# Attention projections: two half-width float32 matmuls in place of three float32r passes

## The edit

The weights and the transposed input are kept as they arrive, in float32. Each matmul group of three float32r passes becomes two float32 matmuls with the same moving operand, one with the first 64 columns of the stationary operand and one with the last 64, written to the upper and the lower 64 partitions. The splits on ScalarE, VectorE and GpSimd go. The weights are loaded straight to their place. The next tile's input lands in a buffer of its own and ScalarE copies it where it rounded it before.

```diff
-        w_hi = [sb(f"w_hi{i}", [P, DC, D], F32R) for i in range(4)]
-        w_lo = [sb(f"w_lo{i}", [P, DC, D], F32R) for i in range(4)]
+        wt = [sb(f"wt{i}", [P, DC, D]) for i in range(4)]
+        xT_next = sb("xT_next", [P, DC, TOK])
         xT = sb("xT", [P, DC, TOK])
-        xT_hi = sb("xT_hi", [P, DC, TOK], F32R)
-        xT_lo = sb("xT_lo", [P, DC, TOK], F32R)
...
-                    sp.dma_start(staged(i), wT_d[w][:, first:end, :]).then_inc(w_in[i], 16)
+                    sp.dma_start(wt[which][:, first:end, :], wT_d[which][:, first:end, :]).then_inc(w_in[i], 16)
...
-                    pool.tensor_tensor(xT_lo[:, :, :], xT[:, :, :], xT_hi[:, :, :].bitcast(F32),
-                                       ALU.subtract).then_inc(xT_ready, 1)
...
-                    act.activation(xT_hi[:, :, :], xT[:, :, :], ACT.Copy).then_inc(xThi_ready, 1)
+                    act.activation(xT[:, :, :], xT_next[:, :, :], ACT.Copy).then_inc(xT_ready, 1)
...
-                def high_piece(i):
-                    act.wait_ge(w_in[i], 16)
-                    act.activation(split_of(w_hi, i), staged(i), ACT.Copy).then_inc(w_hi_ready, 1)
...
-                    act.activation(oT_hi[:, :, :], o_bank(p).rearrange("p (c t) -> p c t", c=DC), ACT.Copy)\
-                       .then_inc(oThi_ready, 1)
+                    act.activation(oT_sb[:, :, :], o_bank(p).rearrange("p (c t) -> p c t", c=DC), ACT.Copy)\
+                       .then_inc(oT_ready, 1)
...
-                for i in range(len(pieces)):
-                    dve.wait_ge(w_hi_ready, i + 1)
-                    dve.tensor_tensor(split_of(w_lo, i), staged(i), split_of(w_hi, i).bitcast(F32),
-                                      ALU.subtract).then_inc(w_ready, 1)
...
-                def oT(t, p):
-                    dve.wait_ge(oThi_ready, 2 * t + p + 1)
-                    dve.tensor_tensor(oT_lo[:, :, :], o_bank(p).rearrange("p (c t) -> p c t", c=DC),
-                                      oT_hi[:, :, :].bitcast(F32), ALU.subtract).then_inc(oT_ready, 1)
...
-                def three(out, stat_hi, stat_lo, mov_hi, mov_lo, c, n=DC):
-
-                    parts = [(stat_hi, mov_hi), (stat_hi, mov_lo), (stat_lo, mov_hi)]
-                    for k, (a, b) in enumerate(parts):
-                        ins = pe.matmul(out, a, b, start=(c == 0 and k == 0), stop=(c == n - 1 and k == 2))
+                def product(out, stat, mov, c):
+
+                    for m in range(2):
+                        rows = slice(L * m, L * m + L)
+                        ins = pe.matmul(out[rows, :], stat[:, rows], mov, start=(c == 0), stop=(c == DC - 1))
                     return ins
...
-                            ins = three(bank[:, TOK * half:TOK * half + TOK], w_hi[w][:, cc, fs], w_lo[w][:, cc, fs],
-                                        xT_hi[:, cc, :], xT_lo[:, cc, :], cc)
+                            ins = product(bank[:, TOK * half:TOK * half + TOK], wt[which][:, cc, P * f:P * f + P],
+                                          xT[:, cc, :], cc)
...
-                        ins = three(M0, xT_hi[:, cc, ts], xT_lo[:, cc, ts], w_hi[2][:, cc, :], w_lo[2][:, cc, :], cc)
+                        ins = product(M0, xT[:, cc, P * tt:P * tt + P], wt[2][:, cc, :], cc)
...
-                        ins = three((M0, M1)[p], oT_hi[:, cc, :], oT_lo[:, cc, :], w_hi[3][:, cc, :], w_lo[3][:, cc, :], cc)
+                        ins = product((M0, M1)[p], oT_sb[:, cc, :], wt[3][:, cc, :], cc)
```

More of the change, by code:

```diff
@@ L91, in attention_phase @@
         landed = sb("landed", [P, 2])
-        oT_hi = sb("oT_hi", [P, DC, P], F32R)
-        oT_lo = sb("oT_lo", [P, DC, P], F32R)
+        oT_sb = sb("oT_sb", [P, DC, P])
         ps = c.enter_context(nc.psum_tensor("ps_a", [P, 8, 512], F32))
@@ L111, in attention_phase @@
         w_in = [sem(f"w_in{i}") for i in range(len(pieces))]
-        w_hi_ready, w_ready = sem("w_hi_ready"), sem("w_ready")
         zeros_ready = sem("zeros_ready")
@@ L115, in attention_phase @@
         bq_ready = sem("bq_ready")
-        xThi_ready = sem("xThi_ready")
         xT_in, xres_in, xT_ready, xb_ready = sem("xT_in"), sem("xres_in"), sem("xT_ready"), sem("xb_ready")
@@ L122, in attention_phase @@
         t_done, probT_done, av_done = sem("t_done"), sem("probT_done"), sem("av_done")
-        o_ready, oT_done, oThi_ready, oT_ready = sem("o_ready"), sem("oT_done"), sem("oThi_ready"), sem("oT_ready")
+        o_ready, oT_done, oT_ready = sem("o_ready"), sem("oT_done"), sem("oT_ready")
         proj_done, y_done = sem("proj_done"), sem("y_done")
[L126 to L133, removed]
         with nc.Block() as block:
@@ L138, in load_xT @@
                 def load_xT(t):
-                    sp.dma_start(xT[:, :, :], xT_d[:, :, bass.ds(t * TOK, TOK)]).then_inc(xT_in, 16)
+                    sp.dma_start(xT_next[:, :, :], xT_d[:, :, bass.ds(t * TOK, TOK)]).then_inc(xT_in, 16)
                 def load_xres(t):
@@ L151, in _ @@
                 load_xT(0)
-                for i, (w, first, end) in enumerate(pieces):
-                    sp.dma_start(staged(i), wT_d[w][:, first:end, :]).then_inc(w_in[i], 16)
+                for i, (which, first, end) in enumerate(pieces):
+                    sp.dma_start(wt[which][:, first:end, :], wT_d[which][:, first:end, :]).then_inc(w_in[i], 16)
                     if i == 1:
@@ L198, in _ @@
                 pool.wait_ge(pool_step, 6)
-                def low_x(t):
-                    pool.wait_ge(xThi_ready, t + 1)
-                    pool.tensor_tensor(xT_lo[:, :, :], xT[:, :, :], xT_hi[:, :, :].bitcast(F32),
-                                       ALU.subtract).then_inc(xT_ready, 1)
-                low_x(0)
                 pool.memset(k_diag[:, :, :, :], 0.0).then_inc(zeros_ready, 1)
@@ L220, in shift, with attention @@
                                        ALU.add).then_inc(shift_done, 1)
-                def attention(t, last):
+                def attention(t):
                     for s in range(8):
                         shift(t, s)
-                        if s == 5 and not last:
-                            low_x(t + 1)
                     residual(t)
-                with pool.Fori(0, NT - 1) as t:
-                    attention(t, False)
-                attention(NT - 1, True)
+                with pool.Fori(0, NT) as t:
+                    attention(t)
                 pool.wait_ge(xb_ready, NT)
@@ L245, in _, with take_x @@
             def _(act):
-                def split_x(t):
+                def take_x(t):
                     act.wait_ge(xT_in, 16 * t + 16)
-                    act.activation(xT_hi[:, :, :], xT[:, :, :], ACT.Copy).then_inc(xThi_ready, 1)
-                split_x(0)
-                def high_piece(i):
-                    act.wait_ge(w_in[i], 16)
-                    act.activation(split_of(w_hi, i), staged(i), ACT.Copy).then_inc(w_hi_ready, 1)
-                for i in range(2):
-                    high_piece(i)
+                    act.activation(xT[:, :, :], xT_next[:, :, :], ACT.Copy).then_inc(xT_ready, 1)
+                take_x(0)
                 act.wait_ge(bias_in, 32)
@@ L260, in _ @@
                 act.wait_ge(bq_ready, 1)
-                high_piece(2)
                 def kq(t, n):
@@ L287, in oT @@
                     act.wait_ge(proj_done, 2 * t + p + 1)
-                    act.activation(oT_hi[:, :, :], o_bank(p).rearrange("p (c t) -> p c t", c=DC), ACT.Copy)\
-                       .then_inc(oThi_ready, 1)
+                    act.activation(oT_sb[:, :, :], o_bank(p).rearrange("p (c t) -> p c t", c=DC), ACT.Copy)\
+                       .then_inc(oT_ready, 1)
                 for n in range(4):
                     kq(0, n)
-                    if n < 2:
-                        high_piece(3 + n)
                 def round_cross_operand(n):
@@ L313, in attention @@
                             act.wait_ge(v_done, 2 * t + 2)
-                            split_x(t + 1)
+                            take_x(t + 1)
                         if last and s < 3:
@@ L415, in attention @@
                             normalise(t, 0)
-                    oT(t, 0)
                     if last:
@@ L422, in attention @@
                         normalise(t, 1)
-                    oT(t, 1)
                     if not last:
@@ L433, in _ @@
             def _(pe):
-                def three(out, stat_hi, stat_lo, mov_hi, mov_lo, c, n=DC):
-                    parts = [(stat_hi, mov_hi), (stat_hi, mov_lo), (stat_lo, mov_hi)]
-                    for k, (a, b) in enumerate(parts):
-                        ins = pe.matmul(out, a, b, start=(c == 0 and k == 0), stop=(c == n - 1 and k == 2))
+                def product(out, stat, mov, c):
+                    for m in range(2):
+                        rows = slice(L * m, L * m + L)
+                        ins = pe.matmul(out[rows, :], stat[:, rows], mov, start=(c == 0), stop=(c == DC - 1))
                     return ins
```

(20 more changed lines are left out.)

## What the kernel has to compute

```python
def _L0_attn_ref(x, Wq, bq, Wk, bk, Wv, bv, Wo, bo):     # x: (32, 64, 512), weights 512 x 512
    q = (x @ Wq.T + bq).reshape(b, l, h, hd).transpose(0, 2, 1, 3)   # h = 32 heads, hd = 16
    k = (x @ Wk.T + bk).reshape(b, l, h, hd).transpose(0, 2, 1, 3)
    v = (x @ Wv.T + bv).reshape(b, l, h, hd).transpose(0, 2, 1, 3)
    scores = jnp.einsum('bhqd,bhkd->bhqk', q, k) / math.sqrt(hd)
    scores = jnp.where(causal, scores, -jnp.inf)
    att = jax.nn.softmax(scores, axis=-1)
    out = jnp.einsum('bhqk,bhkd->bhqd', att, v).transpose(0, 2, 1, 3).reshape(b, l, d)
    return out @ Wo.T + bo
x = _layernorm(x + _L0_attn_ref(...))
x = _layernorm(x + _L0_xattn_ref(x, ctx_4096, ...))
x = _layernorm(x + _L0_ffn_ref(x, ...))
```

## Baseline

| | before |
|---|---|
| time, median of 3 runs | 1122.34 us (1120.48 to 1122.95) |
| span of the profiled execution | 1121.7 us |
| TensorE matmul (PE) | 1069.0 us busy, 95%, 8672 records |
| TensorE weight load (PEld) | 793.0 us, 71% |
| VectorE (DVE) | 681.7 us, 61% |
| ScalarE (ACT) | 554.8 us, 49% |
| GpSimd (POOL) | 427.5 us, 38% |

### Its profile

How to read it: one execution, slowest core, us unless ns; L and a number is a source line. 1 busy time by engine, 2 the same in 40 slices (tenths; PEclk the granted TensorE clock), 3 DMA queues, 4 the chain that set the end, 5 groups by cost and what they waited for, 6 DMA issues and landing times. The chain is left out here.

```text
span 1121.7 us, 24292 instructions
## 1 busy us (share of the span) xinstructions
PE 1069.0 (95%) x8672; PEld 793.0 (71%) x8672; DVE 681.7 (61%) x1358; ACT 554.8 (49%) x1147; POOL 427.5 (38%) x412
## 2 busy tenths in 40 slices
PE   5999999999997879999999999999799999999996
PEld 5578678668665657777777777777577777777774
DVE  3553553553555758888888888888635444443533
ACT  4423423423434656777777776776234343434332
POOL 4412412412414435555555555554222222222222
PEclk9999999999998889999999999999899999999999
DMA  7221021021020452222111122210000000000001
GB/s 231 52 56 37 19 56 37 19 56 37 19 47 13 111 188 48 57 63 47 47 47 47 47 48 62 49 47 10 1 1 1 19 19 19 0 19 19 19 1 38
DMA packets 47609, 49.12 MB, mean 44 GB/s; under 512 B 21728, under 2 KB 31712, under 8 KB 47584
## 3 DMA queue, kind: packets, MB, share of 16 engines
q1 hardware_dynamic: 47584, 48.78, 16.7%
HBM read 31.99 MB, written 4.19 MB: 32 GB/s over the span
## 5 line engine op out<-in xcount | busy, mean ns | idle before, releaser
L712 POOL TENSOR_TENSOR e<-e,q_inv 128x512 f32<-128x512 f32 x128 | 131.0, 1045 | 83.8 <-DVE q_inv L876 81.5
L1258 POOL TENSOR_TENSOR h_lo<-h,h_hi 128x256 f16<-128x256 f32 x112 | 75.1, 671 | 222.5 <-ACT h_hi L1291 221.7
L219 POOL TENSOR_TENSOR prob<-prob,neg_max 128x512 f32<-128x512 f32 x64 | 66.5, 1043 | 225.9 <-DVE neg_max L378 225.9
L1379 DVE TENSOR_TENSOR h<-ps_c,gate 128x256 f32<-128x256 f32 x112 | 47.1, 421 | 160.8 <-ACT gate L1287 160.5
L1287 ACT ACTIVATE gate<-ps_c 128x256 f32<-128x256 f32 x112 | 43.0, 384 | 190.8 <-PE ps_c L1452 190.7
L1066 PEld LDWEIGHTS ps_b<-ident,e 128*128 128x128 f32 x1024 | 120.9, 142 | 21.7 <-POOL e L712 1.9
L1066 PE MATMUL ps_b<-ident,e 128*128 128x128 f32 x1024 | 134.6, 275 | 1.4 <-POOL e L712 1.3
L1452 PE MATMUL ps_c<-x2T_hi,wg 128*128 128x256 f16 x448 | 104.9, 274 | 3.3 <-DVEq L1321 3.3
L1452 PE MATMUL ps_c<-x2T_lo,wg 128*128 128x256 f16 x448 | 104.8, 274 | 0.0
L1452 PE MATMUL ps_c<-x2T_hi,wu 128*128 128x256 f16 x448 | 104.7, 274 | 0.0
L1452 PE MATMUL ps_c<-x2T_lo,wu 128*128 128x256 f16 x448 | 104.6, 274 | 0.0
(11 more groups left out here) (171 smaller groups left out, 2451.4 us busy)
## 6 DMA issues: line engine op xcount, KB each, us to landing
c_raw<-in_ctx SPq DMA_DIRECT2D x32, 256.0 KB, 3.9
x_raw<-y SPq DMA_DIRECT2D x64, 128.0 KB, 2.3
xT<-in_xT SPq DMA_DIRECT2D x8, 512.0 KB, 3.5
xb<-in_x SPq DMA_DIRECT2D x8, 512.0 KB, 3.5
k_diag<-kT SPq DMA_DIRECT2D x64, 64.0 KB, 2.4
ctxT<-in_ctxT SPq DMA_DIRECT2D x32, 128.0 KB, 2.4
out<-result SPq DMA_DIRECT2D x8, 512.0 KB, 2.8
wg<-in_wgT SPq DMA_DIRECT2D x1, 1792.0 KB, 8.0
```

The costliest lines, as they stand in the source:

```text
L219: pool.tensor_tensor(scores, scores, neg_max[:, s % 4, :].unsqueeze(2).broadcast_to([P, HC, L]), ALU.add).then_inc(shift_done, 1)
L712: pool.tensor_tensor(es, es, q_inv[:, n, b, :].unsqueeze(2).broadcast_to([P, XH, HW]), ALU.mult)\
L1258: pool.tensor_tensor(h_lo[:, f, :], h[:, f % 2, :], h_hi[:, f, :], ALU.subtract).then_inc(h_ready, 1)
```

## A guess before measuring

TensorE was taken to set the time, busy 36.27 of 37.00 us. From 1122.3 us, +40 for longer projection blocks and -4 at the start gave about 1159 us, range 1149 to 1171.

## Timing with the edit

The edit cost 3.1% of the run time.

The changed kernel takes 1156.76 us (median of 4 runs, 1155.08 to 1158.01) against 1121.71 us before (median of 4, measured with it): +35.05 us, ratio 1.0313, 95% interval 1.0297 to 1.0329.

A forecast was written before the change was run, and what follows sets the result against it.

The forecast's parts named there:

- The direction and its cause: Attention phase: TensorE sets the time, the splitting is off its path, projection blocks get longer; chance of slower 0.95.
- The price of a block: Projection blocks: a 512-column float32 pair costs about 0.885 us against 0.70; 0.62 us more each, 64 blocks, +40 us.
- Halves side by side: Projection blocks: half-width float32 matmuls overlap and loads do not show, as in the cross phase, 0.23 us a 128-column pair.
- The credit at the start: Kernel start: without splitting TensorE starts some 3 us earlier than 10.62 us, and later weight waits shrink; -4 us.
- a stretch of 37 us: Attention phase: a stretch taken as one tile long, with TensorE busy 36.27 of 37.00 us.
- The way to the other side: Projection blocks: accumulating pairs share a moving operand at two passes' price, blocks about 1.8 us, kernel about 1070 us; chance 0.03.

## Review

### Why the prediction was right

**The direction and its cause: right, shown.** The prediction said that TensorE sets the time in the attention phase, that the removed splitting is off its path, and that the projection blocks get longer. With only the low-part work removed and three float32r passes kept, the kernel took 1118.27 us, 0.28% below the kernel before, and a tile stayed at 41.80 us. With the arithmetic changed too it took 1156.76 us, and a tile 46.55 us. The main cause is therefore the arithmetic: a block of projections over 512 columns (four chunks of the features), which took 2.89 to 2.97 us, takes 3.44 us, and TensorE is busy 98% of the tile. One float32 product of a chunk occupies TensorE for 3.44 / 4 = 0.86 us, where three float32r passes took 0.72 to 0.74 us. The Trainium skill, page "FP8 and Floating Point Precision", section "TensorE Precision Notes", says that true float32 takes four passes. The runs agree, with a price a little below that of four float32r passes: 0.86 us for one float32 matmul over 512 columns, and 0.24 us for a float32r pass.

**The price of a block: right, a little high.** The prediction took the price from the scores, which already used two half-width float32 matmuls side by side: 0.885 us a pair, 0.62 us more a block, +40 us over 64 blocks. A pair measured 0.86 us. A tile's growth of 4.75 us, less 0.16 us by which its one wait grew, is 0.574 us a block, or 36.7 us over 64 blocks; the longer wait in seven tiles, which the prediction did not have, adds 1.1 us. The 0.885 us held a short pause: in the scores the second record started 0.48 us after the first, and the later ones 0.43 us apart, two of which make the 0.86 us. A 256-column pair was met, 3.61 / 8 = 0.45 us. Counting passes alone would have missed more: with four float32r passes instead of three the kernel took 1178.82 us, 22 us more than with float32, since at 512 columns a float32r pass costs 0.239 us and a quarter of a float32 matmul 0.215 us.

**Halves side by side: right.** With the second half-width matmul left out of three chunks in four, the kernel still took 1155.45 us, and with one full-width matmul in place of the pair 1155.84 us. The halves overlap fully, and they buy nothing: a full-width matmul needs the same stream.

**The credit at the start: right in sum by luck, wrong in place.** The prediction expected TensorE to start 3 us earlier, and later weight waits to shrink, -4 us in all. It started 2.23 us earlier, at 8.39 instead of 10.62 us, because the first weights landed for it only at 8.39 us, not at the 7.67 us at which ScalarE had begun before. The scores that open the first full tile came 1.26 us later than before, behind six blocks that had grown by 3.6 us together (0.64 us for each of four over 256 columns, 0.51 us for each of two over 512), so the start is worth -2.3 us. Of this the low parts alone account for 0.74 us, as the kernel without them shows; the rest came with the rounding gone as well, which was not tried by itself.

The other 2 us came at the end of the phase, which the prediction did not look at. There the stretch from the last such scores to the cross phase took 31.11 instead of 32.12 us, although two blocks in it had grown by 1.0 us: -2.0 us. The last output projection waits 0.69 us where it had waited 1.41 us for VectorE's low part, and it runs at full clock, where six passes had stood 0.43 us apart instead of 0.23 us, 1.2 us in all. That the low part caused this is shown: with the low-part work alone removed, that wait was 0.69 us too, the block ran at full clock, and this end was 2.07 us shorter. The sum by the trace is 36.7 + 1.1 - 2.3 - 2.0 = 33.5 us, and the cross phase begins 33.48 us later. The profiled spans differ by 32.4 us, the medians by 35.05 us; single executions of the kernel before spread from 1119.81 to 1124.71 us.

**A slip without weight.** The prediction called a stretch of 37 us one tile long; a tile was 41.80 us. The busy share, 98%, is the same in both.

**The way to the other side: rightly held unlikely.** A pair that shares its moving operand might have cost the price of two passes (0.45 us over 512 columns), for about 1070 us. It costs 0.86 us.

### What to carry to other kernels

Price a change of number format on a saturated TensorE from start-to-start distances of the same instruction form elsewhere in the same trace; here that came within 3% of a pair's price, while the kernel with four float32r passes for three, which is what counting passes alone stands for, was 22 us too high. Work taken off engines that nobody waits for is worth only what it gives at the ends of the phase: here about 3 us of 1122. Splitting a stationary operand of 128 columns into two halves that run side by side brings nothing, and it loses if the halves are ordered far apart (52 us here).

### What the runs showed of the hardware that was not expected

- A float32r pass is dearer than a quarter of a float32 matmul: 0.239 us against 0.215 us at 512 columns over whole blocks (3.83 and 3.44 us), both at the full granted clock. The weight loads differ too (twelve or sixteen full-width loads a block against sixteen half-width ones or eight full-width ones), but with float32 the width of the load did not matter (3.44 us either way). Why float32r streams less tightly was not isolated.
- Half-width matmuls can start out of program order when the 64-column half of the array that they need is free. With each block's halves ordered one after the other the kernel took 1209.06 us, 52 us more than with the halves interleaved and less than the about 1267 us that a strict order would take, an estimate from the 0.86 us of a matmul; a block's first matmul started at 138.02 us, ahead of three records of the block before it (138.45, 138.88 and 139.31 us). The Trainium skill, page "TensorE: Matmul & The Clock Gate", section "Part 3: Packing small matmuls — row/col tiling", says that matmuls start and end strictly in program order. These records and this time don't agree with it, and the measurement decides.
- A wait of 1.41 us before the last output projection was followed by six passes at 0.43 us each, in 2.73 us at a granted clock of 0.50 (1.2 GHz), and then by passes at 0.23 us. With a wait of 0.69 us there, the changed kernel ran the same block at full clock, and so did the kernel with only the low parts left out. These are single profiled executions; that the length of the wait alone decides is not shown.
